# Whole-block split products, three split sets and five pair buffers in the last stage of a two-layer graph kernel

**Trace summary.** The page is one execution under the profiler, slowest core; times in us unless marked ns, Lnnn a source line. Parts: engine busy times, 40 slices in busy tenths (PEclk is TensorE's granted clock), DMA queues, the critical chain, the costliest instruction groups (busy, mean ns, idle before and its releaser), DMA issues.

```text
span 1950.2 us, 15165 instructions
## 1 busy us (share of the span) xinstructions
PE 1810.7 (93%) x4959; PEld 903.7 (46%) x4959; DVE 1692.3 (87%) x1903; ACT 1670.0 (86%) x1379; POOL 76.5 (4%) x126
## 2 busy tenths in 40 slices
PE   6877779798999898999999999999999999999995
PEld 3423324343444343444444444444444566666663
DVE  6998999999998999998989998999994687877787
ACT  8999999999999999999999999999992465555554
POOL 0000000000000000000000000000000000000001
PEclk9999989899999999999999999999999999999997
DMA  8555556676767666666666575666757999999993
GB/s 348 194 181 192 195 208 234 222 272 238 295 252 270 218 261 237 232 255 256 243 236 251 209 260 205 240 248 222 260 220 260 332 365 365 359 384 371 372 347 115
DMA packets 76063, 508.32 MB, mean 261 GB/s; under 512 B 9312, under 2 KB 10208, under 8 KB 18016
## 3 DMA queue, kind: packets, MB, share of 16 engines
q1 hardware_dynamic: 66240, 475.49, 65.4%
q0 software_dynamic: 9760, 31.99, 4.7%
HBM read 491.45 MB, written 15.99 MB: 260 GB/s over the span
## 4 chain that ended last, share of the span: by engine, by line
PE 43%; ACT 31%; DVE 13%; issue 12%; DMA 0%; SPq 0%; ACTq 0%; DVEq 0%; POOL 0%
PE acc L899 16%; ACT wt L418 10%; ACT wt L430 10%; ACT wt L424 8%; PE acc L993 7%; PE acc L928 7%; PE acc L940 3%; DVE wt L610 3%; PE acc L983 3%; DVE pair_lo L791 3%; PE acc L985 3%; PE acc L984 3%; DVE wt L604 2%; ACT pair_hi L494 1%; DMA pair<-in_adj 0%
## 5 line engine op out<-in xcount | busy, mean ns | idle before, releaser
L899 PE MATMUL acc<-wt,msg 128*128 128x512 f32 x2048 | 943.9, 609 | 97.3 <-DVE wt L610 97.3
L604 DVE SCALAR_TENSOR_TENSOR wt<-pair,wt 128x2048 f32<-128x2048 f32 x256 | 586.1, 2289 | 106.3 <-ACT wt L424 103.8
L899 PEld LDWEIGHTS acc<-wt,msg 128*128 128x128 f32 x2048 | 390.8, 195 | 602.4 <-issue 478.9
L610 DVE SCALAR_TENSOR_TENSOR wt<-pair,wt 128x2048 f32<-128x2048 f32 x256 | 584.7, 2284 | 0.0
L418 ACT ACTIVATE wt<-pair 128x2048 f32<-128x2048 f32 x256 | 485.3, 1896 | 9.3 <-PE acc L899 8.2
L424 ACT ACTIVATE wt<-wt 128x2048 f32<-128x2048 f32 x256 | 488.2, 1907 | 5.3
L430 ACT ACTIVATE wt<-wt 128x2048 f32<-128x2048 f32 x256 | 485.0, 1895 | 0.0
L791 DVE TENSOR_TENSOR pair_lo<-pair,pair_hi 128x1024 fp32r<-128x1024 f32 x174 | 210.1, 1219 | 76.7 <-ACT pair_hi L494 75.5
L928 PE MATMUL acc<-pair,tan 128*128 128x512 f32 x504 | 226.6, 592 | 0.0
L993 PE MATMUL acc<-pair,tan 128*128 128x512 f32 x440 | 196.2, 592 | 0.0
L494 ACT ACTIVATE pair_hi<-pair 128x1024 fp32r<-128x1024 f32 x174 | 174.8, 1048 | 16.3 <-PE acc L985 13.7
(11 more groups left out here) (156 smaller groups left out, 740.0 us busy)
## 6 DMA issues: line engine op xcount, KB each, us to landing
pair<-in_adj SPq DMA_DIRECT2D x398, 1024.0 KB, 5.6
other<-in_adj SPq DMA_DIRECT2D x51, 1024.0 KB, 6.9
early_sums<-part POOLq DMA_DIRECT2D x29, 256.0 KB, 5.5
part<-early_sums POOLq DMA_DIRECT2D x29, 256.0 KB, 6.7
x_in<-in_x_cols POOLq DMA_DIRECT2D x16, 256.0 KB, 5.8
tan<-in_x_cols SPq DMA_DIRECT2D x4, 1024.0 KB, 13.4
x_rows<-row POOLq DMA_DIRECT2D x16, 256.0 KB, 3.3
x_in<-x_rows POOLq DMA_DIRECT2D x16, 256.0 KB, 6.3
```

The lines of the kernel that those rows point to most:

```text
L604: v.scalar_tensor_tensor(buf, pair[b % NA][:, :, :], 0.5, buf, ALU.subtract, ALU.mult).then_inc(z_ready, 1)
L610: v.scalar_tensor_tensor(buf, pair[b % NA][:, :, :], 1.0, buf, ALU.is_lt, ALU.mult).then_inc(w_ready, 1)
L899: last = mm(acc0[odd][:, :], msg[:, b, t, :], wt[b % NX][:, t, :], start=(b == 0 and t == 0), stop=(b == NB - 1 and t == T - 1))
```

**Starting point.**

- median of three runs: 1951.65 us (1946.66 to 1954.22)
- the profiled execution's span: 1950.2 us
- TensorE (PE) busy: 1810.7 us, 93%
- VectorE (DVE) busy: 1692.3 us, 87%
- ScalarE (ACT) busy: 1670.0 us, 86%
- DMA from 1640 to 1680 us: share 0.97, 363 GB/s
- DMA from 1880 to 1920 us: share 0.78, 296 GB/s
- TensorE busy from 1840 to 1880 us: 38.45 of 40 us
- ScalarE's half copy `pair_hi` (line 494, 128x1024): 1048 ns each, 174 of them
- mean granted TensorE clock: 0.981

**Computes.**

```python
# layer 0
msg = x @ W0 + B0
weights = where(adj < 1, exp(-(1/adj - 1)**2 / (2 * 0.5**2)), 0)
x = layernorm(x + weights @ msg)
# layer 1, on the Poincare ball, c = 1
h = proj(mobius_matvec(W1, x))
h = proj(mobius_add(h, proj(expmap0(b1))))
x_tangent = logmap0(h)
support = adj @ x_tangent
h = proj(expmap0(support))
xt = relu(logmap0(h))
x = layernorm(x + proj(expmap0(xt)))
```

**Patch.** One preparation of a split product is now one ScalarE and one VectorE instruction on the whole 128x2048 block, where it was two of each on halves. TensorE waits once for the whole `pair_lo`. There are three sets of `pair_hi` and `pair_lo` where there were two; ScalarE may write a set when TensorE has finished the whole split block three splits back (before: the same half two splits back). The last stage has five `pair` buffers where it had seven. A load into a buffer that held a split block now waits only for VectorE's subtraction from it; a load into a buffer that held a plain block still waits for TensorE's product.

```diff
-NL = 7
+NL = 5
...
-NS = 2
-HALVES = (slice(0, T // 2), slice(T // 2, T))
+NS = 3
...
-        def half_count(j, half):
-
-            return (half_done, j + 1) if half == 0 else late_count(SPLIT[j])
+        def unread(m):
+
+            return (lo_ready, SPLIT.index(m) + 1) if m in SPLIT else late_count(m)
...
                 if m < NL:
                     sp.wait_ge(l0_done, min(NB * NB + m - NA + 2, NB * NB))
                 else:
-                    sem_, value = late_count(m - NL)
+                    sem_, value = unread(m - NL)
                     sp.wait_ge(sem_, value)
...
-            def split(m, u):
+            def split(m):
 
                 j = SPLIT.index(m)
                 act.wait_ge(adj_loaded[m % NL], late_loaded(m))
                 if j >= NS:
-                    act.wait_ge(*half_count(j - NS, u))
-                nc.scalar.activation(pair_hi[j % NS][:, HALVES[u], :], pair[m % NL][:, HALVES[u], :],
-                                     ACT.Copy).then_inc(hi_ready, 1)
+                    act.wait_ge(*late_count(SPLIT[j - NS]))
+                nc.scalar.activation(pair_hi[j % NS][:, :, :], pair[m % NL][:, :, :], ACT.Copy).then_inc(hi_ready, 1)
...
             for slot in range(SLOTS + 1):
-                if slot // 2 in SPLIT:
-                    split(slot // 2, slot % 2)
+                if slot % 2 == 0 and slot // 2 in SPLIT:
+                    split(slot // 2)
                 for r, stage in due(slot, LAND_SCALAR):
                     land(r, stage)
...
-            def split(m, u):
+            def split(m):
 
                 j = SPLIT.index(m)
-                dve.wait_ge(hi_ready, 2 * j + u + 1)
-                v.tensor_tensor(pair_lo[j % NS][:, HALVES[u], :], pair[m % NL][:, HALVES[u], :],
-                                pair_hi[j % NS][:, HALVES[u], :].bitcast(f32), ALU.subtract).then_inc(lo_ready, 1)
+                dve.wait_ge(hi_ready, j + 1)
+                v.tensor_tensor(pair_lo[j % NS][:, :, :], pair[m % NL][:, :, :],
+                                pair_hi[j % NS][:, :, :].bitcast(f32), ALU.subtract).then_inc(lo_ready, 1)
...
                     pe.wait_ge(tan_lo_ready, b + 1)
+                    pe.wait_ge(lo_ready, j + 1)
                     for t in range(T):
-                        if t % (T // 2) == 0:
-                            pe.wait_ge(lo_ready, 2 * j + t // (T // 2) + 1)
                         hi, lo = tan_hi[:, b, t, :], tan_lo[:, b, t, :]
...
-                        if t == T // 2 - 1:
-                            last.then_inc(half_done, 1)
```

More of the change, by code:

```diff
@@ L227, in gnn_kernel @@
         lo_ready = sem("lo_ready")
-        half_done = sem("half_done")
         late_done = sem("late_done")
```

**After the run.** The kernel now needs 2.7% more time.

The changed kernel took 2005.39 us (median of four runs, 2002.53 to 2008.03), the kernel before 1950.0 us (four runs). The ratio is 1.0273, 95% interval 1.026 to 1.0287: about 55 us slower.

What follows compares the result with a forecast made beforehand. The prediction took TensorE to set the pace nearly throughout the last stage. From 1951.65 us it took off 3 us for VectorE's overrunning landing work and added 4 us for late loads: 1953 us, range 1943 to 1967.

Steps and rivals of the forecast that it cites:

- The pace: In the last stage TensorE sets the pace nearly throughout; all the change can win back is about 6 us.
- The passes: Whole passes save 0.15 us of VectorE and 0.20 us of ScalarE per split block; 13 us of VectorE, mostly off the path.
- The lead: Preparation ahead of TensorE: two whole passes need 4.2 us within two blocks, 5.5 us, a slack of 1.3 us.
- The loads: Loads behind a plain block wait for the product five blocks back, not seven: some 20 times 0.2 us, costing 4 us.
- The strongest rival: Late blocks stall TensorE 0.8 us each, 16 us less 3, about 1965 us; slower by over 0.5%: chance 0.26.
- The 3 us to be won where VectorE's landing work overruns: A gain of 3 us counted where VectorE's landing work overruns.

**Why the prediction was wrong.**

The forecast was 1953 us with a range of 1943 to 1967; 2005.39 us were measured. The main cause of the slowdown is a serial hand-over between ScalarE and VectorE, up to four times a row. Each engine's program has two slots to a block; the change puts both halves of a block's preparation (ScalarE's copy, VectorE's subtraction) into the first and leaves ScalarE's landing steps, its short work on the row finished before, in the slots between. ScalarE's step waits for VectorE, and VectorE's next pass waits for the copy behind that step. With whole blocks, three sets and five buffers kept and only those landing steps put one slot later, behind ScalarE's next copy, the kernel took 1947.07 us (0.9975 of the kernel before).

- The pace. It said that TensorE sets the pace and that at most about 6 us are to be won. This held for the kernel before: the variant with the steps moved won 5.5 us, and in it a row of twelve blocks took 35.35 us (its TensorE transposes start at 1577.55 and 1612.90), where 35.3 was worked out as the time without loss and the kernel before took 36.7. (The loss in that row is 1.4 us, not the 1.2 that was written.) In the changed kernel TensorE no longer set the pace.
- The passes. It took 2.29 us and 1.90 us for whole passes from layer 0's instructions of that size, and these were measured: 2.289 and 1.901 us. The gain of a larger instruction is real, 2 x 1.219 - 2.289 = 0.149 us a block on VectorE and 2 x 1.048 - 1.901 = 0.195 us on ScalarE. The Trainium skill, "VectorE: DVE Perf Modes", section on the TRN2 errata, says that such instructions pay a fixed extra latency each, so that one large tile pays it once; the trace agrees, with these numbers.
- The lead: this is the step that failed. It compared the length of both passes, 4.2 us, with two blocks of TensorE time, 5.5 us, and found 1.3 us of slack. That holds only if ScalarE prepares the next block while VectorE subtracts from this one. It never asked what each engine's program has between two passes. With the landing step between, one pass has to end before the other begins, and a block then takes 4.9 to 5.2 us from one subtraction to the next, not the 2.3 of the longer pass, against 2.73 us of TensorE. VectorE's wait for ScalarE's copy grew from about 76 to 113 us and TensorE's wait for `pair_lo` from 3 to 47.5 us.
- The order that hid it before. The half passes cost more instructions, but the second half was the work that VectorE did while ScalarE did its landing step: VectorE stood for 0.33 us there, and for 2.32 us in the changed kernel. With only VectorE's pass put back into halves the kernel took 1977.73 us, in spite of more work.
- The loads. It charged 4 us for loads that come late behind a plain block with five buffers in place of seven. The wait exists, and its price depends on the passes. With half passes, five buffers and three sets ScalarE waited 46.9 us for loads at no price: that kernel took 1952.08 us, a ratio of 0.9995 (0.9982 to 1.0009). With whole passes and the landing steps moved, the 3.9 us that TensorE still stood came behind late loads, about the 4 us of the forecast. In the changed kernel the hand-overs hid this: no load stands in the chain of waits of its last stage.
- The strongest rival, 1965 us by late loads that stall TensorE 0.8 us each, had the right sign and the wrong mechanism.
- The 3 us to be won where VectorE's landing work overruns. The changed kernel won nothing there. The variant with the steps moved won 5.5 us in all, but how much of that is the larger passes' and how much the moved steps' was not separated.

How the loss adds up: the last product of the last row ends at 1924.16 + 3.60 = 1927.8 us in the kernel before and at 1981.32 + 3.59 = 1984.9 us in the changed one, 57 us later; what follows takes 22.4 and 20.8 us. TensorE's stops ahead of the split products grew from 3.3 to 47.5 us, so 44 of the 57. These idle times begin at the modelled end of the matmul before, and so are a little short: ahead of 1612.90 us the view has 2.22 us, while from the last matmul's start at 1610.29 it is 2.61 us, where 0.23 is usual, a loss of 2.38. At 0.16 us more for each of 33 more stops (39 against 6) that makes about 5 us, an estimate. Another 5 us or so come from the clock, below. Some 3 us are not attributed.

**What to carry to other kernels.**

Before merging two small instructions into one, look at what the other engines wait for between them: a short step that waits behind a long pass on one engine, and a long pass that waits behind that step on the other, make two parallel passes serial. Draw both programs side by side over one period, with the waits; lengths and buffer counts alone do not show it. Where a larger pass is wanted, move the answering step behind the engine's next long pass, so that it has work while it would wait; here that was one slot. And count stock: in one row two hand-overs cost 0.92 us together while prepared blocks were in store, and the next two 1.74 and 2.22 us.

**What the runs showed of the hardware.**

TensorE's clock fell in the changed kernel after stops of about 2 us. Two windows of it in the last stage, columns as above:

```profile
1694.00:1696.00 2.00, 2.00 (x6) 1.50 (x5) 1.97 (x4) 0.84 (x1) 0.88 (x2) 0.54 0.61 176
1696.00:1698.00 2.00, 2.00 (x7) 1.61 (x6) 2.00 (x2) 0.00 (x0) 0.42 (x1) 0.61 1.00 414
```

Its TensorE timeline there, with the two stops ahead:

```profile
1688.51 0.47 PE L979 MATMUL acc<-pair_hi,tan_hi 128*128 128x512 f32 x1 [1.75 <-DVE pair_lo L788]
...
1693.71 0.47 PE L979 MATMUL acc<-pair_hi,tan_hi 128*128 128x512 f32 x1 [2.20 <-DVE pair_lo L788]
...
1695.16 0.63 PE L980 MATMUL acc<-pair_lo,tan_hi 128*128 128x512 f32 x1
```

TensorE stood for 1.75 and 2.20 us, with one split block between. Then the granted clock was near the lower of its two levels (0.54 and 0.61 in the windows; 1.2 GHz against 2.4), and from 1694.31 to 1697.29 us matmuls started every 0.43 us, where they usually start every 0.23. From 1698 us it was 1.00 again. Seven at 0.2 us more, and one on each side that is slowed in part, make some 1.6 us. Three of the 40 us windows of the last stage show a mean clock of 0.96, so about 5 us of the loss may be the clock's, an estimate and a cost that follows from the stops. It doesn't follow every such pair: after the 1.74 and 2.22 us of row 2, at 1607.69 and 1612.90 us, the granted clock stayed at 1.00. In the kernel before, the clock was 1.00 in every 40 us window from 1480 to 1920 us. The Trainium skill, "Trainium Architecture — The Big Picture", section "What this means for kernel authors", says that TensorE runs at 1.2 or 2.4 GHz depending on recent activity; the trace agrees, with 1.00 before these stops and 0.54 behind them.
